# A gated-loop block on Trainium2: the first two of four row blocks turned by TensorE instead of by DMA

## The edit

Blocks 0 and 1 are turned by TensorE: 8 transposes of 128 x 128 through one bank for each tile, and VectorE multiplies by gamma as it copies the bank to `xhatT`. Blocks 2 and 3 are turned by DMA as before, and ScalarE alone multiplies them by gamma. The order of the units stays block by block, but the out projection of block 0 moves behind unit (1, 7), and those of blocks 0 and 1 stand one behind the other; `y2` has 16 slots instead of 9. The product `yy` is now written into `kk`, so the next copy of k into that buffer waits for `y2`. The loads of the rows of block 1 wait for weight pieces of chunks 1 to 3, and chunks 2 to 4 of the weights come in five pieces instead of two. An identity matrix is loaded first.

```diff
-PARTS = {c: ((0, 1), (1, 2), (2, 3), (3, 4), (4, 5)) if c < 2 else ((0, 2), (2, 5)) for c in range(NCH)}
-GROUPS = []
-for _b in range(NB):
-    for _c in range(NCH):
-        GROUPS += [(m, _b, _c) for m in MATS]
-        if _c == 0 and _b > 0:
-            GROUPS += [("o", _b - 1, i) for i in range(8)]
+PARTS = {c: ((0, 1), (1, 2), (2, 3), (3, 4), (4, 5)) if c < 5 else ((0, 2), (2, 5)) for c in range(NCH)}
+PAIR = [(b, c) for b in range(2) for c in range(NCH)]
+TURN_AT = {(0, 6): (0, 1), (0, 7): (2, 3)}
+NORM_1 = {(0, 2): (0,), (0, 3): (1,), (0, 4): (2,), (0, 5): (3,)}
+APPLY_1 = {(0, 4): (0, 1), (0, 6): (2, 3)}
+NORM_2 = {(1, 2): (0,), (1, 3): (1,), (1, 4): (2,), (1, 5): (3,)}
+APPLY_2 = {(1, 3): (0,), (1, 4): (1,), (1, 7): (2, 3)}
+UNITS = PAIR + [(b, c) for b in range(2, NB) for c in range(NCH)]
...
+GROUPS = [("t", 0, _t) for _t in range(NT)]
+for _b, _c in UNITS:
+    for _m in MATS:
+        GROUPS.append((_m, _b, _c))
+        if _m == "a" and (_b, _c) in TURN_AT:
+            GROUPS += [("t", 1, _t) for _t in TURN_AT[_b, _c]]
+    if (_b, _c) == PAIR[-1]:
+        GROUPS += [("o", 0, i) for i in range(8)] + [("o", 1, i) for i in range(8)]
+    if (_b, _c) == (3, 0):
+        GROUPS += [("o", 2, i) for i in range(8)]
...
+        def turn(b, t):
+            take("t", b, t)
+            pe.wait_ge(applied[1], NT * b + t + 1)
+            for kc in range(NCH):
+                ins = pe.transpose(
+                    bank("t", b, t)[:, :].bitcast(BF16)[:, kc * 128:(kc + 1) * 128],
+                    xn[:, t % 2, kc * 128:(kc + 1) * 128], ident[:, :])
+            ins.then_inc(full_of("t", b, t), 1)
...
+                if name == "a":
+                    for t in TURN_AT.get((b, c), ()):
+                        turn(1, t)
+                if (b, c, lo) == (0, 0, 0) and name in ("a", "q"):
+                    turn(0, 2 if name == "a" else 3)
...
+        turn(0, 0)
+        turn(0, 1)
         project(0, 0, 0, 256)
         project(0, 0, 256, 512)
...
+            if (b, c) == PAIR[-1]:
+                out_projection(0)
+                out_projection(1)
...
+        def turned_tile(b, t):
...
+            ve.tensor_tensor(
+                xhatT[:, b, :, t * 128:(t + 1) * 128],
+                bank("t", b, t)[:, :].bitcast(BF16).rearrange("p (k n) -> p k n", n=128),
+                gam[:, :].unsqueeze(2).to_broadcast([128, NCH, 128]), OP.mult
+            ).then_inc(free_of("t", b, t), 1)
...
         def key(b, c):
-            u = NCH * b + c
+            u = POS[b, c]
             wait_full(ac, "k", b, c)
             if u >= 2:
+                ac.wait_ge(y2_done, u - 1)
+            ac.copy(kk[:, u % 2, :], bank("k", b, c)[:, :]).then_inc(free_of("k", b, c), 1)
...
+        for t, c in enumerate((1, 1, 2, 3)):
+            sp.wait_ge(w_in[c, 4], 16)
+            sp.wait_ge(applied[1], t + 1)
+            load_x(1, t)
...
+        for b in range(2):
             for t in range(NT):
-                reload(b, t)
+                spill(b, t)
+                turn(2, b, t)
+                if t > 0:
+                    reload(b + 1, t - 1)
+            reload(b + 1, NT - 1)
```

More of the change, by code:

```diff
@@ L19 @@
 PAD = 16
-PARTS = {c: ((0, 1), (1, 2), (2, 3), (3, 4), (4, 5)) if c < 2 else ((0, 2), (2, 5)) for c in range(NCH)}
-GROUPS = []
-for _b in range(NB):
-    for _c in range(NCH):
-        GROUPS += [(m, _b, _c) for m in MATS]
-        if _c == 0 and _b > 0:
-            GROUPS += [("o", _b - 1, i) for i in range(8)]
+PARTS = {c: ((0, 1), (1, 2), (2, 3), (3, 4), (4, 5)) if c < 5 else ((0, 2), (2, 5)) for c in range(NCH)}
[6 more added lines that the diff above has]
+UNITS = PAIR + [(b, c) for b in range(2, NB) for c in range(NCH)]
+POS = {u: n for n, u in enumerate(UNITS)}
+GROUPS = [("t", 0, _t) for _t in range(NT)]
[8 more added lines that the diff above has]
+        GROUPS += [("o", 2, i) for i in range(8)]
 for _b in range(NB):
@@ L48, in build_program @@
     gam_d = nc.dram_tensor("gamma", [128, NCH], F32, kind="ExternalInput")
+    id_d = nc.dram_tensor("ident", [128, 128], F32, kind="ExternalInput")
     mu_d = nc.dram_tensor("mu", [128, 2 * NCH], F32, kind="ExternalInput")
@@ L96, in build_program @@
     ss = sb("ss", [128, 2, L], F32)
-    yy = sb("yy", [128, 2, L], F32)
     sg = sb("sg", [128, 2, L], F32)
     xf = sb("xf", [128, NT, D], F32, at=T0)
-    y2 = sb("y2", [128, NCH + 1, L], BF16)
+    y2 = sb("y2", [128, 2 * NCH, L], BF16)
+    ident = sb("ident", [128, 128], BF16)
     gam = sb("gam", [128, NCH], F32)
@@ L117, in build_program @@
     wf_in = [sem("wf_in%d" % i) for i in range(3)]
-    small_in = sem("small_in")
+    gam_in = sem("gam_in")
+    mu_in = sem("mu_in")
+    ident_in = sem("ident_in")
     xin_in = [sem("xin_in%d" % t) for t in range(NT)]
@@ L129, in build_program @@
     applied = {w: sem("applied%d" % w) for w in (1, 2)}
-    gam_v = sem("gam_v")
     gam_s = sem("gam_s")
@@ L159, in y2_slot @@
     def y2_slot(b, c):
-        return NCH if c == 0 and b % 2 else c
+        return NCH * (b % 2) + c
     def mixed(b, j):
@@ L178, in project @@
                     pe.wait_ge(w_in[c, m], 16)
+                if c == 0 and m == 0 and b < 2:
+                    for t in range(lo // 128, hi // 128):
+                        wait_free(pe, "t", b, t)
                 for kc in range(NCH):
[L180 to L187, removed]
+                    if c == 0 and m == 0 and b >= 2:
+                        pe.wait_ge(gam_s, NCH * (b - 2) + kc + 1)
                     ins = pe.matmul(
@@ L196, in out_projection @@
                 pe.wait_ge(wo_in, 16)
-            pe.wait_ge(y2_done, NCH * (b + 1))
+            pe.wait_ge(y2_done, POS[b, NCH - 1] + 1)
             for i in range(8):
@@ L237, in ffn_value @@
                         ins.then_inc(full_of(name, b, i), 1)
+        pe.wait_ge(ident_in, 16)
+        turn(0, 0)
+        turn(0, 1)
         project(0, 0, 0, 256)
         project(0, 0, 256, 512)
[L241 to L246, removed]
+        for b, c in UNITS:
+            if (b, c) != (0, 0):
+                project(b, c)
+            if (b, c) == PAIR[-1]:
+                out_projection(0)
+                out_projection(1)
+            if (b, c) == (3, 0):
+                out_projection(2)
         for b in range(NB):
@@ L264, in statistics @@
             ve.bn_aggr(mv[w][:, t, :], bst[w][:, t, :]).then_inc(agg[w], 1)
+        def turned_tile(b, t):
+            if (b, t) == (0, 0):
+                ve.wait_ge(gam_in, 16)
+            wait_full(ve, "t", b, t)
+            ve.tensor_tensor(
[3 more added lines that the diff above has]
+            ).then_inc(free_of("t", b, t), 1)
         def unit(b, c):
-            u = NCH * b + c
+            u = POS[b, c]
             s = u % 2
@@ L275, in unit @@
                 ve.wait_ge(carried, min(u - 1, NCH * (NB - 1)))
+            if b > 0:
+                ve.wait_ge(carried, POS[b - 1, c] + 1)
             ve.tensor_tensor_scan(
@@ L278, in unit @@
                 OP.mult, OP.add).then_inc(scanned, 1)
+            for t in TURN_AT.get((b, c), ()):
+                turned_tile(1, t)
             wait_full(ve, "q", b, c)
             ve.wait_ge(scanned, u + 1)
-            if u >= 2:
-                ve.wait_ge(y2_done, u - 1)
-            ve.tensor_tensor(yy[:, s, :], ss[:, s, :], bank("q", b, c)[:, :], OP.mult).then_inc(free_of("q", b, c), 1)
+            ve.tensor_tensor(kk[:, s, :], ss[:, s, :], bank("q", b, c)[:, :], OP.mult).then_inc(free_of("q", b, c), 1)
             ve.wait_ge(sg_done, u + 1)
             wait_free(ve, "q", b, c)
-            ve.tensor_tensor(yy[:, s, :], yy[:, s, :], bank("g", b, c)[:, :], OP.mult).then_inc(free_of("g", b, c), 1)
+            ve.tensor_tensor(kk[:, s, :], kk[:, s, :], bank("g", b, c)[:, :], OP.mult).then_inc(free_of("g", b, c), 1)
         def residual(b):
@@ L319, in vector_program @@
         ve.memset(xh2T[:, :, PAD - 1:PAD], 0.0).then_inc(ready_v, 1)
-        for t in range(NT):
+        for t in range(3):
             statistics(1, 0, t, xin)
-        ve.wait_ge(small_in, 32)
-        ve.tensor_scalar(om[:, :], mu[:, :], -1.0, 1.0, OP.mult, OP.add).then_inc(ready_v, 1)
[L324 to L341, removed]
+        turned_tile(0, 0)
+        turned_tile(0, 1)
+        statistics(1, 0, 3, xin)
+        turned_tile(0, 2)
+        turned_tile(0, 3)
+        ve.wait_ge(mu_in, 16)
+        ve.tensor_scalar(om[:, :], mu[:, :], -1.0, 1.0, OP.mult, OP.add).then_inc(ready_v, 1)
+        j = 0
+        for b, c in UNITS:
+            unit(b, c)
+            for t in NORM_1.get((b, c), ()):
+                statistics(1, 1, t, xin)
+            for t in NORM_2.get((b, c), ()):
+                statistics(1, 2, t, xin)
+            if (b, c) == PAIR[-1]:
+                residual(0)
+                residual(1)
+            if (b, c) == (3, 0):
+                residual(2)
+            if b == 2 and 2 <= c < 2 + NT:
+                statistics(1, 3, c - 2, xin)
+            if b == 3:
```

(122 more changed lines are left out.)

## What the kernel has to compute

```python
x = x + attn(layernorm(x), gamma, wq, wk, wv, wa, wg, wo)
x = x + ffn(layernorm(x), W_r, W_k, W_v, mu_r, mu_k)

def attn(x):
    x = rsqrt(sum(x * x) + EPS) * x * gamma * 1024 ** 0.5
    q, k, v, g = x @ wq, x @ wk, x @ wv, x @ wg
    a = sigmoid(x @ wa)
    y[t] = a[t] * y[t - 1] + k[t] * v[t]          # along the sequence
    return (q * y * silu(g)) @ wo

def ffn(x):
    xr = mu_r * x + (1 - mu_r) * x_prev           # x_prev: the row before
    xk = mu_k * x + (1 - mu_k) * x_prev
    return sigmoid(xr @ W_r.T) * (relu(xk @ W_k.T) ** 2 @ W_v.T)
```

## Baseline

| | |
|---|---|
| median of 2 runs | 595.59 us (574.16 and 617.02) |
| the profiled execution | 574.13 us |
| its span, slowest core (core 3) | 572.4 us |
| spans of the 8 cores | 547.0 to 572.4 us |
| TensorE busy, core 3 | 502.6 us, 88% |
| VectorE, ScalarE, GpSimd busy | 259.9, 187.2, 165.7 us |
| share of TensorE in the chain that ended last | 87% |

### Its profile

The page is one execution under the profiler, slowest core; times in us unless marked ns, Lnnn a source line. Parts: engine busy times, 40 slices in busy tenths (PEclk is TensorE's granted clock), DMA queues, the critical chain, the costliest instruction groups (busy, mean ns, idle before and its releaser), DMA issues.

```text
span 572.4 us, 7511 instructions; the slowest of 8 cores (547.0 to 572.4 us)
## 1 busy us (share of the span) xinstructions
PE 502.6 (88%) x2344; PEld 230.9 (40%) x2344; DVE 259.9 (45%) x366; ACT 187.2 (33%) x287; POOL 165.7 (29%) x245
## 2 busy tenths in 40 slices
PE   0400099999999999999999999999999999999997
PEld 0300054444444444444444444444444444444443
DVE  4000034454563644644554767675763472571012
ACT  2200021326132235132244244345361551641311
POOL 3800012231222222221321222125333633633531
PEclk9955579999999999999999999999999999999999
DMA  9999996307260318251032397874125304301012
GB/s 186 149 185 168 180 180 164 75 18 260 90 184 0 38 34 298 71 151 20 19 95 88 115 257 145 148 148 148 20 55 184 110 38 148 111 37 74 38 50 97
DMA packets 48375, 65.51 MB, mean 114 GB/s; under 512 B 35664, under 2 KB 35664, under 8 KB 47824
## 3 DMA queue, kind: packets, MB, share of 16 engines
q1 hardware_dynamic: 44592, 46.16, 27.3%
q0 software_dynamic: 3744, 18.88, 19.8%
HBM read 60.83 MB, written 14.68 MB: 132 GB/s over the span
## 4 chain that ended last, share of the span: by engine, by line
PE 87%; DMA 6%; another core or an unknown queue 5%; DVE 0%; ACT 0%; issue 0%; POOL 0%; DVEq 0%; POOLq 0%; SPq 0%; ACTq 0%
PE pp L188 48%; PE pp L233 19%; PE pp L216 10%; PE pp L202 10%; DMA xhatT<-xn 6%; DMA xin<-x 1%; ACT xn L367 0%; DVE bst L262 0%; DVE rs L317 0%; DVE x L355 0%; POOL rstd L462 0%; DVE xhatT L329 0%; POOL nmr L464 0%; DVE mv L264 0%
## 5 line engine op out<-in xcount | busy, mean ns | idle before, releaser
L188 PE MATMUL pp<-xhatT,wA 128*128 128x512 bf16 (+1 forms) x1320 | 282.1, 377 | 65.7 <-DVE xhatT L329 65.3
L188 PEld LDWEIGHTS pp<-xhatT,wA 128*128 128x128 bf16 x1320 | 130.7, 99 | 216.2 <-issue 67.1
L491 POOL TENSOR_TENSOR y<-yy,sg 128x512 bf16<-128x512 f32 x32 | 42.6, 1330 | 99.5 <-DVE yy L286 99.5
L233 PE MATMUL pp<-wF_r,xr 128*128 128x512 bf16 x256 | 57.9, 379 | 0.0
L233 PE MATMUL pp<-wF_v,ksq 128*128 128x512 bf16 x256 | 57.9, 379 | 0.0
L216 PE MATMUL pp<-xk,wF_k 128*128 128x512 bf16 x256 | 55.9, 379 | 0.0
L202 PE MATMUL pp<-wo,y 128*128 128x512 bf16 x256 | 55.9, 379 | 0.0
L317 DVE TENSOR_TENSOR rs<-pp,rs 128x512 f32<-128x512 f32 x32 | 21.9, 690 | 73.1 <-PE pp L233 73.1
L271 DVE TENSOR_TENSOR kk<-pp,kk 128x512 f32<-128x512 f32 x32 | 22.1, 689 | 70.1 <-ACT kk L380 51.8
L489 POOL COPY carry<-ss 128x1 f32<-128x1 f32 x24 | 4.4, 183 | 153.6 <-DVE ss L276 153.6
L515 POOL TENSOR_TENSOR xf<-xf,rs 128x512 f32<-128x512 f32 x24 | 31.1, 1299 | 51.2 <-DVE rs L317 51.0
(11 more groups left out here) (32 smaller groups left out, 306.4 us busy)
## 6 DMA issues: line engine op xcount, KB each, us to landing
xin<-x SPq DMA_DIRECT2D x16, 512.0 KB, 8.6
x<-x SPq DMA_DIRECT2D x16, 512.0 KB, 6.4
out<-x SPq DMA_DIRECT2D x15, 512.0 KB, 2.9
xf<-out SPq DMA_DIRECT2D x12, 512.0 KB, 4.3
out<-xf SPq DMA_DIRECT2D x12, 512.0 KB, 3.0
wA<-w_attn POOLq DMA_DIRECT2D x6, 768.0 KB, 37.1
wA<-w_attn POOLq DMA_DIRECT2D x6, 512.0 KB, 32.6
wA<-w_attn POOLq DMA_DIRECT2D x10, 256.0 KB, 8.3
```

Of the source, the lines that this page charges most:

```text
L188: ins = pe.matmul(bank(name, b, c)[:, lo:hi], wA[:, c, m, kc * 128:(kc + 1) * 128], xhatT[:, b % 2, kc, lo:hi], start=(kc == 0), stop=(kc ...
L233: ins = pe.matmul(bank(name, b, i)[:, :], src[:, kc, t * 128:(t + 1) * 128], w[:, kc * D + h * 512: kc * D + (h + 1) * 512], start=(kc == ...
L491: po.tensor_tensor(y2[:, y2_slot(b, c), :], yy[:, u % 2, :], sg[:, u % 2, :], OP.mult).then_inc(y2_done, 1)
```

## Measured

Run time went down by 6.7%.

The changed kernel takes 534.66 us (median of 11 runs), the kernel before 574.8 us (median of 10 runs on the same chips). The ratio is 0.9328, with a 95% interval of 0.9293 to 0.9362: 6.7% or some 39 us faster.

What follows compares the result with a forecast made beforehand. Bound by its start, with weights as second bound: block 0 ends at 95 us instead of 140, a gain of 45 us, with nothing to 2 us for the second out projection; 574 us becomes 530 us, range 519 to 545 us.

Steps and rivals of the forecast that it cites:

- The account of the wait: Block 0 before the change: 80 narrow matmuls, then 65.3 us waiting for the gamma pass behind transposes; TensorE resumes at 72.67 us.
- The start: First projection at about 14 us: the shortest weight piece needs 4.7 us to land, first rows normalized by then.
- The small transposes: Block 0 on TensorE: some 6 us for its share of the 64 small transposes, estimated from the 98 ns weight load.
- The weights as second bound: Block 0's weight stream: last piece issued near 26.2 us, landing at most 54.2 us later; then three groups, 5.2 us.
- the 80 us and up to 11 us more of the forecast: Last weight piece lands at 80 us; block 1's rows, 2 MB, cost about 11 us, partly given back by missing transposes.
- 14 + 69 + 6: TensorE's bound for block 0: start at about 14 us, 69 us of matmuls, some 6 us of small transposes.
- the two bounds: TensorE's own work and the weights' landing: both put block 0's end near 90 to 98 us, taken as 95.
- The clock: Block 0: short waits for weights might keep the granted clock at 0.50, as while TensorE idles.
- The strongest rival: Clock at 0.50: block 0 takes 138 us, ends at 152 us; kernel 586 us; chance of over 2% slower 0.02.
- The second out projection: Behind block 0: waits for a spill and reload of the same buffer; eight banks give about 14 us; nothing to 2 us.
- a little bandwidth given back: Weight stream: the missing transposes give back part of the about 11 us that block 1's rows cost.

## Afterwards

### Why the prediction was right

It said 530 us, 519 to 545 us, and faster with a chance of 0.95. Measured: 534.66 us, 0.9328 of the kernel before (0.9293 to 0.9362). What carried it was where block 0 ends. The forecast was for the profiled execution, which took 538.0 us; its slowest core ended block 0 4.5 us later than the 95 us forecast and took 4.4 us more behind it than an undisturbed core, together the whole of what lies between 574.1 - 45 = 529.1 and 538.0 us.

**The main cause.** The last DMA transposes of block 0 met a stream of 10 MB of weights in the DMA engines. Alone such a transpose lands in 3.0 us; beside the weights the last two took 24.2 and 50.8 us, and TensorE stood idle from 26 to 72.67 us in unit (0, 0), on the slowest core. With the block turned on TensorE that unit starts at 15.16 us and block 0 ends at 93.8 to 99.8 us over the cores, against 140.1 us on the slowest core of before. With the transposes of blocks 0 and 1 on TensorE and nothing else changed the kernel took 0.9382 of before (0.9309 to 0.9454), so these two turns carry 6.2% of the 6.7%.

**The account of the wait: right but for a count.** It said that 80 narrow matmuls ran ahead of the long wait. There were 40; the other 40 are the first of the 360 from 72.67 us on. And of the 65.3 us of waiting, 18.9 us were the start of the kernel, before the first projection. Neither enters the sum, which goes by the end of block 0.

**The start: right.** The first projection was predicted at about 14 us, measured at 15.16 us.

**The small transposes: right.** Predicted at 6 us for all 64. The six groups of them on core 7, the slowest, took 1.01, 1.01, 0.61, 0.61, 1.91 and 1.06 us, together 6.2 us.

**The weights as second bound: right, the sum somewhat short.** Predicted: block 0 ends between 90 and 98 us, at 95 us. Measured: 93.8 to 99.8 us, 99.5 us on the slowest core. The last weight piece landed at about 90 us, close to the 80 us and up to 11 us more of the forecast, but TensorE didn't wait for it: its last wait for weights ended at 82.10 us, for a piece of unit (0, 6). It waited six times for weights, 8.1 us in all, and these waits came on top of its own 89 us (14 + 69 + 6). The forecast took the two bounds as separate ends; the short waits on the way added to TensorE's own work instead. This term was 4.5 us short.

**The clock: right to dismiss it.** The strongest rival said that short waits would hold the granted clock at 0.50 and cost the whole gain, 586 us. On the slowest core, in ten windows of 10 us from 10 to 110 us, it was 1.00 nine times and 0.83 once (80 to 90 us).

**The second out projection: right on six of eight cores.** Predicted at nothing to 2 us. Two cores waited for ScalarE's copy of k behind it, 2.3 and 1.5 us. The slowest core, which waited 2.3 us, needed 4.4 us more behind block 0 than an undisturbed one, as its granted clock also stood at 0.93 in the 15 us with the wait and at 0.97 in the 25 us after: the term was short there. With ScalarE's order changed so that none waits, the kernel took 535.81 us, the same within its interval.

**What the prediction didn't see.** It counted the removed transposes of block 1 only as a little bandwidth given back. Beside block 0's they carry more than a third of the gain. On the slowest core of the kernel before they ran at 103 to 130 us, behind the weights, at 3.0 us each, and cost nothing (two cores that began block 0 sooner waited 9.5 and 8.2 us for them); it is block 0's early start that moves them into the stream. With block 0 alone on TensorE the kernel took 552.99 us, 0.9633 of before: block 1's first transpose then lasted 43.46 us and TensorE waited 19.3 us for ScalarE, which waited for the `xn` buffer. Since the change removes both groups, the sum came out right all the same; for a change of block 0 alone the same reasoning would have missed by some 20 us.

**Why the transposes are late there.** The prediction said that they stand in queues full of weights. That is shown: with the weights of chunks 1 to 7 held back until block 0 was turned, the four DMA transposes landed by 29.4 us instead of 72 us. What their time follows isn't the bytes ahead of them, though, but packets: a weight load has 144, a transpose 1,056. While the last transposes of block 0 were in flight, from 26 to 70 us on the slowest core of the kernel before, each of the two queues moved 1,941 packets, 7.37 MB of weights and 0.49 MB of transposes. At equal counts a transpose lasts as long as 1056 / 144 = 7.3 weight loads, as an estimate from these numbers; in the counts above 7.3 to 7.8 loads went by with one, in runs with small, medium and large loads. That its own number of packets counts rests on the equal counts; no run changed that number. With the same bytes in loads of 1,280 KB instead of 512 and 768 KB the gamma pass came at 99 us on the slowest core and the kernel took 1.0481 of before (1.0411 to 1.0551); in loads of 256 KB it came at 51 us (core 3), and the kernel took 0.9892 (0.981 to 0.9975), as block 1's first transpose then lasted 26.63 us there and 48.0 and 48.5 us on the two slowest cores. The longest transpose of block 0 lasted 24.4 to 29.2 us with the small loads, 24.7 to 50.8 us with those of before, and 64.4 to 78.5 us on seven cores with the large ones; on the eighth it was 31.3 us, and why isn't shown.

### What to carry to other kernels

A transpose of 1,056 small packets, issued here beside a long stream of larger ones, moved one packet for each of the stream's (1,941 and 1,941 in 44 us) and took 24.2 and 50.8 us instead of 3.0 us; the longest of block 0's took up to 78.5 us with larger loads in the stream and up to 29.2 us with smaller ones. So look in the trace for the same operation's time to landing inside and outside of the stream before costing it. When a start is pulled forward, follow every transfer behind it to the place where it will now be issued; one that was free may land in the stream that the first one has just left, and a fix of the first alone gave little more than half of the gain here (3.7% of 6.7%). When such transfers can't be moved to another engine, holding the stream back until they have landed gets some of it with one wait (2.7% here alone, 5.0% with block 1 on TensorE).

### What was not expected of the hardware

- A weight load had 144 packets at 256 KB as at 2,048 KB, and the size of the loads beside it moved a transpose's landing: last landing of block 0's transposes at 50 us (256 KB), 72 us (512 and 768 KB), both on core 3, and 99 us (1,280 KB, core 2).
- Two DMA queues moved the same number of packets for 44 us, whatever their bytes: 1,941 packets of 7.37 MB in all and 1,941 of 0.49 MB.
- Alone, a transpose of 256 KB landed in 3.0 us, about as soon as a store of 512 KB in 2.9 us. Beside the weights the last two of block 0 took 24.2 and 50.8 us, where a row load of 512 KB took 8.6 to 16.3 us.
- A row load behind a transpose in the same queue was held up with it: with block 0 alone on TensorE, the load of 512 KB issued at 60.73 us, behind the first transpose of block 1, took 41.8 us.
- With one wait of TensorE of 2.3 us behind block 0, a core came out 4.4 us behind the undisturbed ones: the granted clock was 0.93 in the 15 us with the wait and 0.97 in the 25 us after.
